# Attention by heads: separate projections of 64 columns, scores on halves of TensorE's rows, weighted sums on halves of its columns

## What was changed

Each head's query, key and value now come from its own 64 columns of w_q, w_k and w_v, kept as high and low parts; the weights are no longer turned and joined. `project` makes two heads' queries or keys for a group at a time, ScalarE copies them to float32. A step M treats eight heads of one sequence: `scores` writes even heads to one bank and odd heads to the other by float32 matmuls on rows 0 to 63 or 64 to 127, `values` makes eight heads' values at once, `weighted` puts even heads into columns 0 to 63 and odd heads into 64 to 127, and `outputs1` applies w_o. The turning of context and queries and the fetching for the next group move three steps ahead.

```diff
-NK = (H1 // HQ) * G
+NM = 2 * G
+NK = 2 * NM
+AHEAD = 4
...
-        wqk_h, wqk_l = sb("wqk_h", [P, H1, P], F32R), sb("wqk_l", [P, H1, P], F32R)
-        wvo_h, wvo_l = sb("wvo_h", [P, H1, P], F32R), sb("wvo_l", [P, H1, P], F32R)
+        w_hi = [sb(f"w{n}_h", [P, H1 * D1], F32R) for n in "qkv"]
+        w_lo = [sb(f"w{n}_l", [P, H1 * D1], F32R) for n in "qkv"]
+        wo = sb("wo", [P, NM, P])
...
-        for K in range(-NK, NS + NK):
-            if 0 <= K + 4 < NS:
-                job["key", K + 4] = len(job)
-            if 0 <= K + 1 < NS:
-                job["val", K + 1] = len(job)
-            g, k = K // NK, K % NK
+        for K in range(-NK, NJ + NK):
+            M, g, k = K // 2, K // NK, K % NK
+            if K % 2 and 0 <= M < NS:
+                job["val", M] = len(job)
+            if 0 <= K + 2 * AHEAD < NJ:
+                job["proj", K + 2 * AHEAD] = len(job)
             if k == 6 and 0 <= g - 1 < NG:
                 job["mlp_x", g - 1] = len(job)
             if k == 7 and 0 <= g - 1 < NG:
                 job["mlp_s", g - 1] = len(job)
-            if k == 8 and 0 <= g + 1 < NG:
+            if k == 5 and 0 <= g + 1 < NG:
                 job["ctx", g + 1] = len(job)
-            if k == 12 and 0 <= g + 1 < NG:
+            if k == 9 and 0 <= g + 1 < NG:
                 job["query", g + 1] = len(job)
+            if K % 2 and 0 <= M - 1 < NS:
+                job["out", M - 1] = len(job)
...
-            def turned_weights(w, half):
-                act.wait_ge(w_turned.sem, w_turned.at(w, half + 1))
-                sc.activation((qT, kT, vT)[w][:, 512 * half:512 * half + 512], XB[half][:, :], ACT.Copy).then_inc(w_read.sem, 1)
-
-            def joined_high(w, q):
-                act.wait_ge(w_joined.sem, w_joined.at(w, q + 1))
-                sc.activation(joined((wqk_h, wvo_h)[w], q), heads4(JB[w][q]), ACT.Copy,
-                              scale=(D1 ** -0.5, 1.0)[w]).then_inc(join_high.sem, 1)
+            def weights_high(w):
+                act.wait_ge(qkv_in, 48)
+                sc.activation(w_hi[w][:], w_s[w], ACT.Copy, scale=(D1 ** -0.5, 1.0, 1.0)[w]).then_inc(split_high, 1)
...
-            def key_high(n):
-                act.wait_ge(u_done.sem, u_done.at(n))
-                sc.activation(uh[n // HQ % 2][:, n % HQ, :], ring("key", n)[:, :], ACT.Copy).then_inc(uh_ready.sem, 1)
-
-            def exponentials(K):
-                act.wait_ge(a_max.sem, a_max.at(K))
-                act.wait_ge(pt_done.sem, pt_done.at(K - 3))
-                m = pm[K % 4]
-                for i in range(HQ):
-                    last = sc.activation(pr[K % 3][:, i, :], ABANK[K % 2][:, P * i:P * i + P], ACT.Exp,
-                                         bias=m[:, 0, i:i + 1], accum_out=m[:, 1, i:i + 1])
+            def projected(J):
+                U = J // 8
+                act.wait_ge(u_done.sem, u_done.at(J))
+                if U >= 2:
+                    act.wait_ge(a_done.sem, a_done.at(G * (U - 1) - 1))
+                dst = (kt, qt)[J % 8 // 4][U % 2]
+                sc.activation(dst[:, J % 4, :], ring("proj", J), ACT.Copy).then_inc(ring_free[bank_of("proj", J)], 1)
+
+            def exponentials(M, i):
+                Q = 2 * M + i
+                act.wait_ge(a_max.sem, a_max.at(Q))
+                act.wait_ge(pt_done.sem, pt_done.at(Q - 4))
+                m = pm[Q % 4]
+                for c in range(HQ):
+                    last = sc.activation(pr[Q % 4][:, c, :], ABANK[i][:, P * c:P * c + P], ACT.Exp,
+                                         bias=m[:, 0, c:c + 1], accum_out=m[:, 1, c:c + 1])
                 last.then_inc(p_exp.sem, 1)
...
-                if 0 <= K + 4 < NS:
-                    key_high(K + 4)
-                if 0 <= K < NS:
-                    exponentials(K)
+                if K % 2 == 0 and 0 <= M < NS:
+                    exponentials(M, 0)
+                if 0 <= K + 2 * AHEAD < NJ:
+                    projected(K + 2 * AHEAD)
...
+                if K % 2 == 0 and 0 <= M < NS:
+                    exponentials(M, 1)
...
+            def row_max(M, i):
+                dve.wait_ge(a_done.sem, a_done.at(M))
+                dve.wait_ge(r_ready.sem, r_ready.at(2 * M + i - 4))
+                v.reduce_max(pm[(2 * M + i) % 4][:, 0, :], heads4(ABANK[i]), AX, negate=True).then_inc(a_max.sem, 1)
+
+            def row_scale(M, i):
+                m = pm[(2 * M + i) % 4]
+                dve.wait_ge(p_exp.sem, p_exp.at(2 * M + i))
+                v.reciprocal(m[:, 2, :], m[:, 1, :]).then_inc(r_ready.sem, 1)
+
+            def turned_probs(M, i):
+                dve.wait_ge(pt_done.sem, pt_done.at(2 * M + i))
+                dve.wait_ge(pv_done.sem, pv_done.at(M - 1))
+                v.tensor_copy(flat(pts[i]), PTB[:, :]).then_inc(pts_ready.sem, 1)
+
+            def values(M):
+                dve.wait_ge(v_done.sem, v_done.at(M))
+                dve.wait_ge(pv_done.sem, pv_done.at(M - 3))
+                v.tensor_copy(flat(vv[M % 3]), ring("val", M)[:, :]).then_inc(ring_free[bank_of("val", M)], 1)
+
+            def head_rows1(M):
+                dve.wait_ge(pv_done.sem, pv_done.at(M))
+                dve.wait_ge(wo_done.sem, wo_done.at(M - 2))
+                v.tensor_copy(flat(ot[M % 2]), ring("out", M)[:, :]).then_inc(ring_free[bank_of("out", M)], 1)
...
-                if 0 <= K - LAG < NS:
-                    turned_probs(K - LAG)
-                if 0 <= g - 1 < NG and k == 3:
-                    residual3(g - 1)
-                if 0 <= K < NS:
-                    row_max(K)
-                if 0 <= K + 4 < NS:
-                    key_low(K + 4)
-                if 0 <= K + 1 < NS:
-                    values(K + 1)
-                if 0 <= K - 1 < NS:
-                    row_scale(K - 1)
+            for K in range(-NK, NJ + NK + 3):
+                M, g, k = K // 2, K // NK, K % NK
+                if K % 2 == 0:
+                    if 0 <= M < NS:
+                        row_max(M, 0)
+                    if 0 <= M - 1 < NS:
+                        turned_probs(M - 1, 0)
+                    if 0 <= M < NS:
+                        row_max(M, 1)
+                        row_scale(M, 0)
+                else:
+                    if 0 <= M - 1 < NS:
+                        turned_probs(M - 1, 1)
+                    if 0 <= M < NS:
+                        values(M)
...
+                if K % 2:
+                    if 0 <= M < NS:
+                        row_scale(M, 1)
+                    if 0 <= M - 1 < NS:
+                        head_rows1(M - 1)
...
-            def turn_weights(w, half):
...
-            def join(w, q):
...
-            def scores(K):
-                g, qd, b = K // NK, K // HQ % 2, K % G
+            def scores(M):
+                U, b = M // G, M % G
                 if b == 0:
-                    pe.wait_ge(ring_free, freed("query", g))
-                    pe.wait_ge(ring_free, freed("key", K + HQ - 1))
-                if K == 0:
+                    for J in (8 * U + 6, 8 * U + 7):
+                        pe.wait_ge(*freed("proj", J))
+                if M == 0:
                     pe.wait_ge(yT_ready.sem, yT_ready.at(NB - 1))
-                pe.wait_ge(p_exp.sem, p_exp.at(K - 2))
+                pe.wait_ge(p_exp.sem, p_exp.at(2 * M - 1))
                 cols = slice(P * b, P * b + P)
-                split(heads4(ABANK[K % 2]), x3h[g % 2][:, b, :], x3l[g % 2][:, b, :],
-                      uh[qd][:, :, cols], ul[qd][:, :, cols], True, True).then_inc(a_done.sem, 1)
-
-            def key_side(n):
-                g, h = n // NK, n % NK
-                if h == 0:
-                    pe.wait_ge(ring_free, freed("ctx", g))
-                ring_wait("key", n)
-                split(ring("key", n)[:, :], wqk_h[:, h, :], wqk_l[:, h, :], flat(cTh[g % 2]), flat(cTl[g % 2]),
-                      True, True).then_inc(u_done.sem, 1)
-
-            def values(K):
-                g, qd, b = K // NK, K % NK // HQ, K % G
-                ring_wait("val", K)
-                cols = slice(HQ * qd, HQ * qd + HQ)
-                split(heads4(ring("val", K)[:, :]), cTh[g % 2][:, b, :], cTl[g % 2][:, b, :],
-                      wvo_h[:, cols, :], wvo_l[:, cols, :], True, True).then_inc(v_done.sem, 1)
+                for c in range(HQ):
+                    for i in range(2):
+                        part = slice(D1 * i, D1 * i + D1)
+                        last = pe.matmul(ABANK[i][:, P * c:P * c + P], qt[U % 2][part, c, cols], kt[U % 2][part, c, cols],
+                                         start=True, stop=True)
+                last.then_inc(a_done.sem, 1)
+
+            def project(J):
+                U, j = J // 8, J % 8
+                g, cols = U // 2, slice(P * (4 * (U % 2) + j % 4), P * (4 * (U % 2) + j % 4) + P)
+                ring_wait("proj", J)
+                if J == 0:
+                    pe.wait_ge(split_low, 3)
+                if j < 4:
```

(192 more changed lines are left out.)

128 lines of the change are left out of this document (39 added, 89 removed).

## What the kernel has to compute

```python
def _L1_xattn_ref(query, key, value, w_q, w_k, w_v, w_o):   # query: layernorm(x); key, value: ctx
    HEADS, HEAD_DIM = 16, 64
    scale = HEAD_DIM ** (-0.5)
    q = (query @ w_q).reshape(B, Q, HEADS, HEAD_DIM).transpose(0, 2, 1, 3)
    k = (key @ w_k).reshape(B, Kl, HEADS, HEAD_DIM).transpose(0, 2, 1, 3)
    v = (value @ w_v).reshape(B, Kl, HEADS, HEAD_DIM).transpose(0, 2, 1, 3)
    scores = jnp.einsum('bhqd,bhkd->bhqk', q, k) * scale
    attn = jax.nn.softmax(scores, axis=-1)
    out = jnp.einsum('bhqk,bhkd->bhqd', attn, v)
    out = out.transpose(0, 2, 1, 3).reshape(B, Q, HEADS * HEAD_DIM)
    return out @ w_o
x = x + _L1_xattn_ref(_layernorm(x, axis=-1), ctx_1024, ctx_1024, ...)
```

## The kernel as it stood

| | before |
|---|---|
| median of 3 runs | 995.74 us (994.98 to 997.01) |
| profiled execution | 994.37 us, span 992.6 us |
| TensorE matmul busy, whole span | 890.6 us (90%), 5322 instructions |
| VectorE, ScalarE, GpSimd busy | 671.4, 588.9, 456.9 us |
| 700 to 800 us: PE, DVE, ACT, POOL busy | 95.14, 75.66, 64.53, 55.66 us, granted clock 1.00 |
| 40 to 300 us: PE busy | 225.74 us, granted clock 0.69 |

### Profiler output for the unedited kernel

The page is one execution under the profiler, slowest core; times in us unless marked ns, Lnnn a source line. Parts: engine busy times, 40 slices in busy tenths (PEclk is TensorE's granted clock), DMA queues, the critical chain, the costliest instruction groups (busy, mean ns, idle before and its releaser), DMA issues.

```text
span 992.6 us, 17093 instructions
## 1 busy us (share of the span) xinstructions
PE 890.6 (90%) x5322; PEld 669.1 (67%) x5322; DVE 671.4 (68%) x1647; ACT 588.9 (59%) x1876; POOL 456.9 (46%) x502
## 2 busy tenths in 40 slices
PE   4999999986679799979999999999999999999965
PEld 3545545533657688858787777878877778778751
DVE  4446867876757566658787677777776877777740
ACT  3556655544447466646666766667666575676633
POOL 4224577755322255615556265364562644634220
PEclk9997756655589899999999999999999999999985
DMA  6100111110265555510000010100100100000000
GB/s 173 65 11 23 33 41 33 40 44 19 86 212 146 163 167 179 173 56 17 15 12 12 1 41 3 29 15 2 35 9 4 40 1 20 14 2 11 1 12 11
DMA packets 51499, 48.93 MB, mean 49 GB/s; under 512 B 8257, under 2 KB 37969, under 8 KB 51409
## 3 DMA queue, kind: packets, MB, share of 16 engines
q1 hardware_dynamic: 47312, 39.44, 13.2%
q0 software_dynamic: 4096, 8.40, 2.9%
HBM read 31.04 MB, written 16.78 MB: 48 GB/s over the span
## 4 chain that ended last, share of the span: by engine, by line
PE 57%; POOL 13%; issue 13%; ACT 9%; DVE 8%; DMA 1%; SPq 0%; ACTq 0%; POOLq 0%; DVEq 0%
PE bank L1817 9%; PE bank L1471 8%; PE bank L1465 6%; PE bank L1467 5%; PE bank L1466 5%; POOL routed L545 4%; PE pair L1465 4%; PE pair L1467 4%; PE pair L1466 4%; ACT fzone L688 3%; ACT fzone L933 2%; PE pair L1571 2%; ACT rzone L926 2%; PE bank L1559 2%; DVE rzone L1389 2%
## 5 line engine op out<-in xcount | busy, mean ns | idle before, releaser
L634 POOL TENSOR_TENSOR fzone<-fzone 128x512 f32<-128x512 f32 x128 | 133.1, 1040 | 237.1 <-DVE fzone L1380 237.0
L1471 PE MATMUL bank<-ident,fzone 128*128 128x128 f32 x888 | 146.6, 291 | 50.9 <-ACT fzone L688 22.1
L933 ACT ACTIVATE fzone<-pair,fzone 128x128 f32<-128x128 f32 x512 | 180.6, 371 | 15.2 <-DVE fzone L1376 15.2
L1471 PEld LDWEIGHTS bank<-ident,fzone 128*128 128x128 f32 x888 | 111.1, 150 | 76.4 <-issue 30.0
L926 ACT ACTIVATE rzone<-bank 128x512 fp32r<-128x512 f32 x128 | 76.5, 598 | 142.5 <-PE bank L1467 142.4
L1389 DVE TENSOR_TENSOR rzone<-bank,rzone 128x512 fp32r<-128x512 f32 x128 | 88.3, 690 | 81.1 <-ACT rzone L926 80.9
L1817 PEld LDWEIGHTS bank<-fzone 128*128 128x128 f32 x1024 | 130.1, 191 | 18.8 <-issue 6.7
L1817 PE MATMUL bank<-fzone 128*128 128x128 f32 x1024 | 136.8, 277 | 1.0 <-DVE fzone L1385 1.0
L545 POOL DMA_INDIRECT routed<-fzone,idx x64 | 64.4, 1006 | 96.6 <-issue 93.4
L933 ACT ACTIVATION_READ_ACCUMULATOR fzone<-pair,fzone 128x1 f32 x512 | 108.4, 212 | 0.0
L1385 DVE COPY fzone<-bank 128x512 f32<-128x512 f32 x128 | 87.4, 683 | 22.5 <-PE bank L1471 21.5
(11 more groups left out here) (279 smaller groups left out, 1904.4 us busy)
## 6 DMA issues: line engine op xcount, KB each, us to landing
fzone<-in_L_ffn_w_dram SPq DMA_DIRECT2D x46, 256.0 KB, 3.1
fzone<-routed SPq DMA_DIRECT2D x23, 256.0 KB, 4.0
yout<-fzone SPq DMA_DIRECT2D x23, 256.0 KB, 4.2
routed<-fzone SPq DMA_DIRECT2D x17, 256.0 KB, 3.1
fzone<-in_ctx_dram SPq DMA_DIRECT2D x16, 256.0 KB, 3.1
fzone<-in_x_dram SPq DMA_DIRECT2D x8, 256.0 KB, 3.2
out_dram<-fzone SPq DMA_DIRECT2D x8, 256.0 KB, 2.4
routed<-fzone,idx POOLq DMA_INDIRECT x64, 2.3
```

The source lines that it names most:

```text
L634: gp.tensor_tensor(pr[K % 3], pr[K % 3], pm[K % 4][:, 2, :].unsqueeze(2).to_broadcast([P, HQ, P]), ALU.mult).then_inc(p_ready.sem, 1)
L933: last = sc.activation(pr[K % 3][:, i, :], ABANK[K % 2][:, P * i:P * i + P], ACT.Exp, bias=m[:, 0, i:i + 1], accum_out=m[:, 1, i:i + 1])
L1471: last = pe.transpose(dst[:, P * b:P * b + P], src[:, b, :], ident[:])
```

## Measured

The edit saved 1.2% of the run time.

The changed kernel takes 984.71 us (983.26 to 985.34) where the kernel before takes 996.38; the ratio is 0.9875, 95% interval 0.9844 to 0.9905. That is some 12 us faster, where 64 were forecast.

A forecast was written before the change was run, and what follows sets the result against it. The prediction took TensorE to bind attention: 6.9 us per two quads becoming 5.7 gives back 77 us, partly lost to ScalarE's loop, leaving about 60. With some 4 us before attention it predicted 932 us, range 898 to 978.

The forecast's parts named there:

- 60 us of gain in cross attention: Attention stage: 57 to 58 us per group instead of 65, about 60 us less in all.
- the forecast had 77: Attention, TensorE's work: 6.9 us per two quads falls to 5.7, giving back 1.2 x 64 = 77 us, part lost again.
- TensorE binds.: Attention stage, 440 to 960 us: the chain of waits is nearly all TensorE's, together 3.4 us of each 4.06 us quad.
- The plain step of 5.7 us: Attention, eight heads: TensorE's products, transposes, w_o, scores and weighted sums sum to 5.7 us, against 6.9 per two quads before.
- a loop through ScalarE, 5.5 us: Attention: next scores wait for the second exponentials; scores, maximum, two exponential sets, one copy and handovers take 5.5 us.
- The short matmuls overlap.: Scores and weighted sums: eight float32 matmuls each on halves of rows or columns overlap, each eight costing 0.89 us.
- The other side's case: Scores and weighted sums: short matmuls don't overlap, each eight cost 1.8 us, time ends near 1,030; slower given 0.10.
- The row for row strips: Trace evidence for overlap: four passes over two row strips take 0.85 us where one 512-column pass takes 0.43.
- The waits on ScalarE.: Attention: ScalarE's loop of 5.5 us, plus its MLP and normalisation work, disturbs TensorE's; 57 to 58 us per group expected.
- the two loops: Attention: TensorE's 5.7 us of work and the 5.5 us loop through exponentials, called equal in length and disturbing each other.
- Before attention.: Ahead of attention: dropping the weight turns and joins gives some 4 us more, a guess from their count.

## Review

### Why the forecast had the sign and missed the size

The forecast was 932 us (898 to 978), by 60 us of gain in cross attention and 4 ahead of it. Measured were 984.71 us, against 996.38.

In this part a plain step is the work on eight heads with nothing of the MLP beside it, a steady group is one of the five groups in the middle (four sequences, eight steps), and the times from first to last are those between VectorE's first and last maximum of the scores.

**The main cause.** TensorE was relieved of half of what was forecast, and less than half of that became time. By pieces of the chain of waits, its own work for eight heads went from 6.82 to 6.24 us (1.09 + 1.09 + 0.89 + 0.44 + 0.89 + 0.44 + 0.70 + 0.70), which is 37 us over 64 steps; the forecast had 77. From first to last 16.4 us came out, 44%; the forecast had 60 of 77, 78%. That so little became time is because in a good part of each group other engines come last: TensorE's pieces of the chain were 40.9 of a steady group's 65.4 us before, and became some 33 of 64.4, nearly 8 us less, while the rest, on ScalarE, VectorE and GpSimd, grew from 24.5 to some 31 us. Cuts show the same. With a third of the split products left out, the kernel before had 60 us less on TensorE and 27.4 came out; the changed kernel had 45 less and 6.5 came out (some 13 by estimate without the drops of the clock that came with it). One exponential in place of four, on ScalarE alone, took 18.7 us off the changed kernel.

**"TensorE binds."** This is the first step that failed. It was read from a chain of waits said to be nearly all TensorE's, with TensorE 95% busy from 700 to 800 us. The chain that it was read from, 690 to 760 us, has no piece of TensorE from 728.7 to 746.9 us. Work taken off TensorE in such a stretch brings nothing: in the changed kernel one fills steps 3 to 5 of a steady group, and these took 26.7 us with and without a third of the split products (at the same clock). And where the chain is TensorE's, it names who was last, not how far behind the next one is: with TensorE lighter by 0.47 us a quad, the plain quads in the first group of the kernel before ran into GpSimd's loop of 3.0 us, against TensorE's 3.41.

**The plain step of 5.7 us.** This is the second step that failed, and the term of the sum that was mis-sized: a plain step took 6.5 us. By pieces: weighted sums and scores 1.09 each instead of 0.89 (0.40 together), the first product after the short matmuls 0.89 instead of 0.70 (0.19), the second turn 0.61 instead of 0.44, which began just as VectorE's copy of the first had ended (0.17), and VectorE's copy of the values just behind the projection beside it (0.06). So 0.59 of it is TensorE's own work. In the forecast's sum, 8 times the excess is 6.4 us of the 6.9 by which a group (64.4) lies above the forecast (57.5); that is bookkeeping, as in the middle steps of a group TensorE isn't last. Below 6.5 us lies another floor which the forecast didn't look for: with 0.7 us less on TensorE the plain step still took 6.2 us, by a loop of turn, copy, turn, copy, copy of the values, weighted sums, scores. The forecast had priced a loop through ScalarE, 5.5 us, and none through VectorE's copies. The Trainium skill, "TensorEngine Tiling (Array Packing)", PSUM Bottleneck, says that after a fourfold speed-up of TensorE by tiling the copy out of PSUM may become the bottleneck. Here the tiling is twofold, and copies out of PSUM held 1.3 of the 6.2 us, most of the rest being TensorE's.

**The short matmuls overlap.** This held. The other side's case, no overlap and 1,030 us, was tested by issuing all of one half and then all of the other: 1044.1 us, sixteen passes 1.58 to 1.64 us. But the full factor of two was taken from passes with narrow strips, 32 rows or columns wide; the 64-wide ones of 128 columns reached 1.5. The row for row strips was a weak witness besides: its four float32 passes had 256 columns each, and 0.85 us is twice the 0.43 of the one bf16 pass of 512 columns beside it, so these two figures alone show no overlap. The column strips do: eight passes of 512 columns in 0.99 us, where eight of 128 columns on the full array take 0.89.

**The waits on ScalarE.** The forecast expected the two loops to disturb each other at steps with MLP and normalisation work, about 12 us a group; it was 12.4 (64.4 less 8 times 6.5), where the kernel before lost 10.8 (65.4 less 16 times 3.41). So the size was right; still, 1.6 of the 2.6 us a group that the plain steps gained were given back there. Moving one ScalarE copy that waits for the MLP's sums behind the first exponentials took 1.6 us off each steady group; replacing four exponentials by one took 2.5.

**Before attention.** The 4 us did not come: without the turned and joined weights TensorE was busy for 15.8 instead of 25.0 us in the first 40, but the expert stage ended at 430.4 us as before (430.6). Instead the first maximum came 5.2 us later: the first scores need all eight projections of half the heads, and from 437 to 446 us the granted clock was 0.50 in the changed kernel and 1.00 before. In the run with the MLP's copy moved the clock was 1.00 there, and the gap from the last expert row to the first maximum was 18.3 us, against 20.4 and, before, 15.0; so some 3 us are the order of the work.

### What to carry to other kernels

Before pricing work taken off the busiest engine, add up the chain of waits by engine over one whole period, and only count on the part that is that engine's; here it was 41 of 65 us in a kernel whose TensorE was 95% busy. For that part, work out the loops through the other engines for the same step and forecast the longest: the rival was little more than 10% behind. A cheap test is to cut a known amount of its work and see how much becomes time: here 27 of 60 us. With both score banks in one step, an instruction that stands ahead of the exponentials in ScalarE's queue and waits for another engine can add to the step (here 1.6 us a group), so try the work of a neighbouring stage behind them.

### What was unexpected of the hardware

Alternating halves of 64 rows or columns moved the chain by 64 to 68 ns a pass of 128 columns, the same passes one half after the other by 99 to 103 ns, and a pass on the full array by 111 ns (0.89 us for eight). The first split product behind a set on halves of the rows took 0.43 us instead of 0.23, in either order of the halves; why is open. A lighter TensorE can be a slower one: with a third of the split products gone it had little to do in the fifth step of each steady group, and in four of the five the granted clock then fell. In one of them the sixteen passes of the next set, 1.09 us otherwise, took 1.98 us at a granted clock of 0.57.
